# Gram strips of three key sets formed within the front's last six turns, norms made within the first triangle

## The diff under test

In turns 4 to 9 ScalarE makes one half's key blocks of sets 0 to 2 in each turn, for all 8 heads (VectorE's five of eight are left for set 3). TensorE forms the strips of these sets in two places of each turn, ScalarE copies them out, and the DMA queue stores them within the front; strips 3 and 4 of set 2 and all of set 3 come after it. Blocks and copies of these sets have places of their own in the arena. Value transposes come before the norm sums, and values are copied to `h` once that is saved. Norms and factors are called within steps 6 and 7 of `triangle(0)`, the second half's diagonal in step 5 instead of 3, the scaled keys in steps 9 to 12 instead of 4 to 7.

```diff
+        kbd_front = [cut(RINGS, [4, HG, n * CH]) for c, n in HALVES]
+        staged_front = [cut(RINGS + 2 * CH * CH * NB + SET * s, [HG, NC, CH]) for s in range(2)]
-        vt = [cut(TAIL + SET * s, [HG, NC, HD]) for s in range(2)]
+        vt = [h[:, :, :].rearrange("p n c -> p (n c)")[:, SET * s:SET * s + SET].rearrange(
+            "p (h c d) -> p h c d", h=HG, c=NC) for s in range(2)]
...
+        def gram_groups(n, gap):
+            at = n - 4 - (1 if gap == 0 else 0)
+            s, second = at // 2, at % 2
+            if at < 0 or s >= NS - 1 or n > B + 1:
+                return s, ()
+            return s, ((1,), (3, 4))[second] if gap == 0 else ((0,), (2,))[second]
...
@@ the DMA queue @@
+                if b >= 3:
+                    grams_out((b - 3) // 2, (b - 3) % 2, 2 if b % 2 else 5)
...
-            for s in range(NS):
-                grams_out(s, 0, 2)
-                grams_out(s, 1, 5)
-                if s:
-                    grams_in(s - 1, 0)
+            sp.wait_ge(gp_taken, 5 * NS - 5)
+            for s in range(NS - 1):
+                grams_in(s, 0)
+            grams_out(NS - 2, 1, 5)
+            grams_out(NS - 1, 0, 2)
+            sp.wait_ge(gp_stored[1][1], 64)
+            for s in range(NS - 2):
+                grams_in(s, 1)
             grams_in(NS - 1, 0)
-            for s in range(NS):
+            grams_out(NS - 1, 1, 5)
+            for s in range(NS - 2, NS):
                 grams_in(s, 1)
@@ ScalarE @@
-            def turn(b, prev, old):
+            def turn(b, prev, old, number=0):
                 if old is not None:
                     for n in range(3):
                         unit_in(old, n)
                 if b is not None:
                     mix_front(b)
+                gram_out(*gram_groups(number, 0), 6)
+                if 4 <= number < 2 * NS + 2:
+                    key_blocks(act, nc.scalar.mul, number - 4, range(HG)).then_inc(kbd_act, 1)
                 if old is not None:
                     for n in range(3, 6):
                         unit_in(old, n)
                     beta_out(old)
                     for n in range(6):
                         unit_out(old, n)
+                gram_out(*gram_groups(number, 1), 6)
                 if prev is not None:
                     mix_back(prev)
...
-            for e in range(2):
+            for e in range(2 * NS - 2, 2 * NS):
                 key_blocks(act, nc.scalar.mul, e, (5, 6, 7)).then_inc(kbd_act, 1)
...
+            gram_out(NS - 2, (3, 4))
+            gram_out(NS - 1, range(5))
@@ VectorE @@
-            for e in range(2, 2 * NS):
-                key_blocks(dve, V.tensor_scalar, e, range(5), ALU.mult).then_inc(kbd_ready, 1)
...
-                    if p == 0 and j == 3:
+                    if p == 0 and j == 5:
                         diagonal(1)
-                    if p == 0 and 4 <= j < 8:
-                        keys_scaled(j - 4)
+                    if p == 0 and j == 6:
+                        norms()
+                    if p == 0 and j == 7:
+                        factors()
+                    if p == 0 and 9 <= j < 13:
+                        keys_scaled(j - 9)
...
             dve.wait_ge(yt_zero, 1)
-            norms()
-            factors()
             dve.wait_ge(vt_done, 10)
             diagonal(0)
@@ TensorE @@
+            def turn(b, prev, old, coming, number=0):
                 if old is not None:
                     pe.wait_ge(x1T_ready, old.n + 2)
+                    grams_taken(number - 1, 1)
                     proj(old, range(0, 3))
                 if prev is not None:
                     project(prev)
+                grams(old, number, 0)
                 if b is not None:
                     sums(b)
                 if old is not None:
+                    grams_taken(number, 0)
                     proj(old, range(3, 7))
                 if coming is not None:
                     front(coming)
+                grams(old, number, 1)
                 if prev is not None:
                     turn_x1(prev)
...
             pe.wait_ge(taken, 7 * B)
-            for s in range(NS):
-                gram_of(s)
+            gram_of(NS - 2, (3, 4))
+            gram_of(NS - 1, range(5))
+            (the value transposes, which stood behind the norm sums)
```

More of the change, by code:

```diff
@@ L317, in vit_block @@
         kbd_ready = sem("kbd_ready")
-        kbd_used = sem("kbd_used")
         gp_done = sem("gp_done")
@@ L454, in key_blocks @@
             c, n = HALVES[half]
-            if e >= 2:
-                eng.wait_ge(kbd_used, e - 1)
+            blocks = kbd_front[half] if s < NS - 1 else kbd[half]
             k = KQ[:, s, c:c + n, :, 0, :].rearrange("p c j t -> p j c t")
             for r in heads:
-                out = kbd[half][:, :, r, :].rearrange("p j (c t) -> p j c t", t=CH)
+                out = blocks[:, :, r, :].rearrange("p j (c t) -> p j c t", t=CH)
                 last = masked(out, k, mask8[:, r, 0:1], None, *how) if how else masked(out, k, mask8[:, r, 0:1])
@@ L469, in key_rows_free, with gram_staged @@
                 eng.wait_ge(wk_done, c - KB + 1)
+        def gram_staged(s):
+            return staged_front[s % 2] if s < NS - 1 else staged[1]
+        def gram_groups(n, gap):
[4 more added lines that the diff above has]
+            return s, ((1,), (3, 4))[second] if gap == 0 else ((0,), (2,))[second]
         def rows_free(eng, c):
@@ L508, in _, with grams_out @@
             reload_x(fixed(2))
+            def grams_out(s, p, groups):
+                c, n = HALVES[p]
+                sp.wait_ge(gp_taken, 5 * s + groups)
+                for j in range(4):
+                    sp.dma_start(gram[p][4 * s + j].rearrange("h r x -> r h x"),
+                                 gram_staged(s)[32 * j:32 * j + 32, :, c:c + n].rearrange("p h c t -> p h (c t)")
+                                 ).then_inc(gp_stored[p][s % 2], 16)
             for b in range(B):
@@ L702, in _ @@
             turn(None, fixed(B - 1))
-            pool.wait_ge(kbd_used, 2 * NS)
+            pool.wait_ge(gp_done, 5 * NS)
             nc.gpsimd.memset(arena[:, R3:R3 + NC * 2 * CH * CH], 0.0).then_inc(yt_zero, 1)
@@ L793, in beta_out, with gram_out @@
                 nc.scalar.copy(bet[b.slot][0:NH, :], ps[0:NH, 6 + b.slot, 0:T]).then_inc(taken, 1)
-            def turn(b, prev, old):
+            def gram_out(s, units, bank=0):
+                if s == 2 and 0 in units:
+                    for p in range(2):
+                        act.wait_ge(gp_stored[p][0], 64)
+                for k in units:
+                    c, n = 4 * k, min(4, NC - 4 * k)
+                    act.wait_ge(gp_done, 5 * s + k + 1)
+                    nc.scalar.copy(gram_staged(s)[:, :, c:c + n, :].rearrange("p h c t -> p c h t"),
+                                   ps[:, bank + (5 * s + k) % 2, 0:n * P].rearrange("p (c h t) -> p c h t", c=n, h=HG)
+                                   ).then_inc(gp_taken, 1)
+            def turn(b, prev, old, number=0):
                 if old is not None:
@@ L817, in _ @@
             for n in range(2, B):
-                turn(fixed(n), fixed(n - 1), fixed(n - 2))
-            turn(None, fixed(B - 1), fixed(B - 2))
-            turn(None, None, fixed(B - 1))
+                turn(fixed(n), fixed(n - 1), fixed(n - 2), n)
+            turn(None, fixed(B - 1), fixed(B - 2), B)
+            turn(None, None, fixed(B - 1), B + 1)
             act.wait_ge(act_ready, 6 * B)
@@ L860, in diagonal_near @@
                 nc.scalar.activation(rr[p], rv[p], ACT.Ln).then_inc(act_step, 1)
-                act.wait_ge(act_step, p + 3)
+                act.wait_ge(act_step, 2 if p == 0 else 4)
                 nc.scalar.activation(rr[p], rr[p], ACT.Exp, scale=-0.5).then_inc(rr_near, 1)
@@ L865, in _ @@
                 o, c, n = k // 5, 4 * (k % 5), min(4, NC - 4 * (k % 5))
-                if k % 5 == 0:
-                    for p in range(2):
-                        act.wait_ge(gp_stored[p][o], 64 * (NS // 2))
+                if k == 0:
+                    act.wait_ge(h_saved, 16 * B)
                 act.wait_ge(vt_done, k + 1)
@@ L872, in _ @@
                                ).then_inc(vt_taken, 1)
+            for s in range(2, NS):
+                nc.scalar.activation(sq[s].rearrange("p c j r -> p (c j r)"),
+                                     KQ[:, s].rearrange("p c j w t -> p (c j w t)"), ACT.Square).then_inc(sq_ready, 1)
             diagonal_near(0)
+            act.wait_ge(nv_ready, 2)
+            nc.scalar.activation(ny[:, :], nv[:, :], ACT.Ln).then_inc(act_step, 1)
+            act.wait_ge(act_step, 3)
+            nc.scalar.activation(ny[:, :], ny[:, :], ACT.Exp, scale=-0.5).then_inc(nv_near, 1)
             act.wait_ge(ny_ready, 1)
@@ L1252, in keys_scaled @@
                     dve.wait_ge(kt_stored[s % 2], 64)
-                else:
-                    dve.wait_ge(vt_stored[s], 16 * (G // 2))
+                if s == 1:
```

(47 more changed lines are left out.)

## The computation

```python
q = jax.nn.silu(_short_conv(q, conv_q)); k = ...; v = ...
q = _l2norm(q); k = _l2norm(k)                  # per head, 16 channels
q = q * dk ** (-0.5)
def step(S, inp):                               # along the 257 tokens
    q_t, k_t, v_t, b_t = inp
    v_new = (v_t - jnp.einsum('bhd,bhdm->bhm', k_t, S)) * b_t[..., None]
    S = S + jnp.einsum('bhd,bhm->bhdm', k_t, v_new)
    return (S, jnp.einsum('bhd,bhdm->bhm', q_t, S))
```

## Baseline

| | |
|---|---|
| median of 3 runs | 818.64 us (815.68 to 820.3) |
| the profiled execution's own time | 816.41 us |
| its span | 814.6 us, granted TensorE clock 0.83 |
| one turn of the front, 133.18 to 153.69 us | PE 16.09, DVE 19.22, ACT 11.62 us busy |
| key blocks and strips, 202.32 to 229.29 us | PE 19.60, DVE 21.71, ACT 25.55 us busy |
| norm sums, 229.42 to 254.17 us | PE 24.75 us busy; DMA 84% busy, 191 GB/s |
| triangle(0), 268.58 to 312.46 us | DVE 43.74 us busy |
| strips to HBM | 16 stores of 144 KB and 16 of 128 KB |
| strips back | 4 loads of 576 KB (13.3 us to landing) and 4 of 512 KB (6.2 us) |
| keys and values back | 4 loads each of 544 KB (6.2 and 9.1 us to landing) |

### Its profile

The page is one execution under the profiler, slowest core; times in us unless marked ns, Lnnn a source line. Parts: engine busy times, 40 slices in busy tenths (PEclk is TensorE's granted clock), DMA queues, the critical chain, the costliest instruction groups (busy, mean ns, idle before and its releaser), DMA issues.

```text
span 814.6 us, 16846 instructions
## 1 busy us (share of the span) xinstructions
PE 584.2 (72%) x6284; PEld 418.6 (51%) x6285; DVE 429.3 (53%) x1066; ACT 315.0 (39%) x702; POOL 148.4 (18%) x181
## 2 busy tenths in 40 slices
PE   2887777764798400666687578609999999999940
PEld 2665555543698300445566467505656565656530
DVE  2598899986732999970666745831111111111116
ACT  1144555555943400867644331102333333333313
POOL 3231222210030000000610003750111111111112
PEclk9898999997875855765699675759999999999985
DMA  5110111000594576104020791231111111111127
GB/s 145 46 41 26 40 40 40 15 28 14 134 252 95 108 154 211 33 15 96 17 107 5 267 352 50 96 131 33 46 45 45 45 45 45 41 50 45 46 65 264
DMA packets 56830, 68.74 MB, mean 84 GB/s; under 512 B 7952, under 2 KB 46904, under 8 KB 56384
## 3 DMA queue, kind: packets, MB, share of 16 engines
q1 hardware_dynamic: 52160, 57.32, 25.1%
q0 software_dynamic: 3520, 9.49, 3.3%
q10 hardware_dynamic: 1088, 1.05, 0.5%
HBM read 39.60 MB, written 23.66 MB: 78 GB/s over the span
## 4 chain that ended last, share of the span: by engine, by line
PE 56%; DVE 19%; ACT 8%; issue 6%; POOL 4%; DMA 4%; ACTq 1%; SPq 1%; DVEq 0%; POOLq 0%
PE ps L1879 17%; PE ps L1894 8%; PE ps L1596 5%; DVE arena L1151 5%; DVE arena L1228 3%; PE ps L1659 3%; PE ps L1565 3%; PE ps L1814 3%; PE ps L1770 2%; PE ps L1887 2%; POOL expert_in L723 2%; ACT arena L460 2%; PE ps L1756 2%; ACTq L884 1%; PE ps L1710 1%
## 5 line engine op out<-in xcount | busy, mean ns | idle before, releaser
L1879 PE MATMUL ps<-arena 128*128 x320 | 152.0, 598 | 1.1 <-ACT arena L1011 1.1
L1512 DVE TENSOR_TENSOR pair_id<-other,arena 128x1 uint32<-128x1 f32 x40 | 6.4, 159 | 182.2 <-DMA pair_out<-arena,pair_id 182.1
L1879 PEld LDWEIGHTS ps<-arena 128*128 128x128 f32 x320 | 58.2, 192 | 43.3 <-issue 41.3
L1894 PE MATMUL ps<-arena 128*128 x320 | 75.8, 380 | 0.8 <-ACT arena L1021 0.8
L731 POOL DMA_INDIRECT pair_out<-arena,pair_id x40 | 38.5, 963 | 206.2 <-ACT arena L1026 203.1
L1151 DVE SCALAR_TENSOR_TENSOR arena<-arena,taps 128x257 f32<-128x257 f32 x144 | 64.0, 514 | 7.7 <-ACT arena L778 7.5
L1710 PE MATMUL ps<-arena 64*32 64x128 f32 (+1 forms) x1088 | 20.7, 282 | 59.8 <-DMA arena<-arena 54.9
L1894 PEld LDWEIGHTS ps<-arena 128*128 128x128 f32 x320 | 57.8, 190 | 7.7 <-issue 1.5
L1596 PE MATMUL ps<-arena 128*128 128x257 f32 x192 | 55.2, 435 | 5.5 <-ACT arena L767 5.5
L1596 PEld LDWEIGHTS ps<-arena 128*128 128x128 f32 x192 | 39.5, 216 | 18.7 <-ACT arena L767 6.7
L1710 PEld LDWEIGHTS ps<-arena 64*32 64x32 f32 x1088 | 16.4, 119 | 63.5 <-DMA arena<-arena 55.1
(11 more groups left out here) (219 smaller groups left out, 1152.1 us busy)
## 6 DMA issues: line engine op xcount, KB each, us to landing
arena<-in_W SPq DMA_DIRECT2D x24, 512.0 KB, 9.0
arena<-expert_in SPq DMA_DIRECT2D x40, 129.0 KB, 2.1
arena<-pair_out SPq DMA_DIRECT2D x8, 512.0 KB, 6.8
gram<-arena SPq DMA_DIRECT2D x16, 144.0 KB, 3.5
arena<-gram SPq DMA_DIRECT2D x4, 576.0 KB, 13.3
arena<-arena SPq DMA_DIRECT2D x16, 144.0 KB
v_rows<-arena SPq DMA_DIRECT2D x16, 136.0 KB, 3.0
k_rows<-arena SPq DMA_DIRECT2D x16, 136.0 KB, 4.1
```

The costliest lines, as they stand in the source:

```text
L1879: last = mm(ps[:, bank + j.slot, :], xsT[:, j.slot, c * P:(c + 1) * P], w[:, ds(e, 1), c, :].rearrange("p o f -> p (o f)"), start=(c == 0) ...
L1894: last = mm(ps[:, 6, 0:C], hidT[:, j.slot, f * P:(f + 1) * P], w3[:, ds(e, 1), f, :].rearrange("p o c -> p (o c)"), start=(f == 0), stop=( ...
```

## Measured

The edit saved 1.2% of the run time.

| | before | changed |
|---|---|---|
| median | 818.74 us (815.68 to 820.30) | 809.19 us (806.95 to 809.90) |
| ratio to before | | 0.9882, 95% interval 0.9843 to 0.9921 |
| the profiled execution's own time | 816.41 us | 808.71 us |
| its span, granted clock | 814.6 us, 0.830 | 806.9 us, 0.833 |

The change is faster by 1.2%, 9.5 us by the medians. It was forecast at 801 us, so about half of the gain looked for is there.

A forecast was written before the change was run, and what follows sets the result against it. The serial chain before the first triangle was taken as the bound, then the strip reloads. Starting 29 us earlier, less 5 within the triangle and 7 for reloads, nets 17 us: 801 us, range 790 to 811.

The forecast's parts named there:

- The front comes about 7 us later: Front, key blocks added on ScalarE: turns 4 to 7 lose about 0.5 us each, turns 8 and 9 1 and 4.
- The strips' reload becomes the limit of the triangle's start: Before the first triangle: about 4.3 MB at 191 GB/s, some 22 us from 212; triangle at about 240 us, 29 earlier.
- Within the triangle norms and factors add 3 us and waits perhaps 2: First triangle: norms and factors add 3 us of VectorE work, waits for sums and transposes perhaps 2 us.
- The reload of keys and values, now in front of the inverse's transfers, costs about 7 us: Behind the first triangle: later scaled keys put 8.5 us of reload issues before the inverse's transfers, costing about 7 us.
- The way to 826 us: Front: key blocks delay every turn by 5.2 us, 31 in all, giving about 826 us; slower overall had chance 0.07.

## Review

### Why the prediction was right in its direction and held the time, but 8 us too hopeful

**The main cause of the measured gain, 818.74 to 809.19 us (0.9882, interval 0.9843 to 0.9921).** The norm sums, which end at 254 us, and the work behind them stood last ahead of the first triangle. The change takes them out of the way and shortens the path of the Gram strips, which is then the limit; the triangle starts at 243.38 us against 268.58, 25.2 us earlier. Of that, 3.4 us go into a longer triangle and 15.2 us into a longer wait behind it, from the triangle's end to TensorE's restart with the inverse (33.6 against 18.3 us), where the reload of keys and values now stands ahead of half of the inverse's transfers. What is left is 25.2 - 3.4 - 15.2 = 6.6 us at that restart; the profiled spans differ by 7.7 us, the medians by 9.5 us.

With only the norms moved, the triangle started 22.2 us earlier, but it was 6.7 us longer, 3.2 of them a wait for the norm sums, and the wait behind it was 14.6 us longer: 0.9 us were left at the restart, and the kernel took 0.9980 of before's time (0.9944 to 1.0016), no gain that can be told from none. With the strips formed in the front but the norms ahead of the triangle again, the triangle started 2.8 us earlier than before, the restart came 2.6 us earlier, and the kernel took 0.9909 (0.9868 to 0.9949). Added to the moved norms, the strips in the front bring 5.6 us at the restart: the triangle starts another 3.0 us earlier and is 3.3 us shorter, as the norm sums start 5 us earlier (229.22 against 234.25 us) and nothing waits for them; the wait behind it is 0.6 us longer.

Point by point:

- *The front comes about 7 us later: half a microsecond in each of turns 4 to 7, 1 and 4 us in turns 8 and 9, which have no mixing and so no idle time on ScalarE.* The sum was right, 7.7 us (202.32 to 210.03), but with some luck: its parts were off both ways. The copy that closes a turn moved from 169.34 to 170.21 us through turn 7 and from 189.51 to 191.02 us through turn 8. So turns 4 to 7 cost 0.9 us together, turn 8 0.6 us and turn 9 6.2 us. In turns with a projection the eight key blocks fitted into the 5.29 us that ScalarE sat idle; turn 8 had idle time too, 4.18 us of it in one piece.
- *The strips' reload becomes the limit of the triangle's start: the last piece at 234 us, the triangle at 240 us, 29 us earlier.* Right in kind, 4 us too early. The last piece landed at 237.9 us. The chain there is a store of strips that took 8.13 us to land and a load that took 7.16 us; stores of that size had a median of 3.1 to 3.5 us before. Three reloads had been issued on the same queue just ahead of that store.
- *Within the triangle norms and factors add 3 us and waits perhaps 2.* The triangle grew by 3.4 us (43.9 to 47.3 us). The sums ended at 254.6 us, before step 6 asked for them, and there was no wait for them. With the norms moved alone, where the sums ended later (261.5 us), VectorE did wait 3.2 us.
- *The reload of keys and values, now in front of the inverse's transfers, costs about 7 us.* **This is the term that was mis-sized.** The mechanism was right, the size was half: 15.2 us. The forecast went by the 8.5 us of issues while they were hidden. But these issues took 12.6 us (290.92 to 303.50 us) once they stood in the way, and they could not start before the last store of keys had landed, 4.66 us after its issue and at the triangle's end. SyncE's half of the inverse was then issued 12.9 us after the triangle's end, and its issues took 16.1 us against 12.6 before. With the values' loads behind the inverse the stretch fell from 33.6 to 24.4 us, and the kernel to 0.9780 of before's time (0.9698 to 0.9861).
- *What is lost there, the queue's issuing or the bytes?* Issuing is a part. When the same four loads of values stood on ScalarE's queue in the same stretch, SyncE came to the inverse 10.2 us sooner after the triangle's end, and the stretch fell by 4.3 us, to 29.3. The Trainium skill, page "DMA: Bandwidth & Descriptors", section "Issuing engines are not separate DMA queues", says that transfers of all engines run on the same 16 DMA engines, and that issuing from several saves only sequencer time, usually small beside the transfer itself. The trace fits in that loads on another queue gave back less than loads taken out of the way (4.3 against 9.2 us); but 4.3 us was not small beside the 13.2 us that such a load took to land (median). The other 4.9 us can be the bytes, or ScalarE's issuing of the values ahead of its own half of the inverse (3.1 us); no run tells these apart.
- *The rest of the loss.* 24.4 us with the values behind the inverse is still 6.1 us more than before, and with the values gone into the triangle it was 22.8, 4.5 us more. Keys, which must land before TensorE's next stage whatever the order, are then the only reload ahead of the inverse. That they are what is left is argued from the queue's timeline; no run took them away.
- *The way to 826 us: key blocks delay every front turn by their whole 5.2 us.* It did not come about, except in turn 9.

In sum the forecast was 29 - 5 - 7 = 17 us, and the trace has 25.2 - 3.4 - 15.2 = 6.6 us at the restart. The start was put 4 us too early, the triangle's own loss 1.6 us too high, the reload 8 us too low. The time of 809.19 us lies 2 us inside the upper end of the range of 790 to 811 us. The medians differ by 3 us more than the restart does, which no term covers, so that it lies inside is partly luck.

### What to carry to other kernels

Where two chains end at one point, price each part of a change by the chain that it leaves standing, and follow the gain to the next wait: here the norms' move alone brought the triangle's start 22.2 us forward, and 0.9 us were left of it at TensorE's restart. And when work is moved later within a stage, look at what is queued behind it in order: a reload that had hidden under the stage's second half came out in front of the one transfer that the next stage waits for. Its price was more than the sum of its issue times while it was hidden: the wait behind the triangle grew by 15.2 us, against 8.5 us of issues before, as the reload had to wait for its last producer and its issues took longer (12.6 us).

### What the runs showed of the hardware

More bytes moved per microsecond with loads on two queues than on one; what makes the difference is open. Between 299 and 306 us the changed kernel loads keys and values by SyncE's queue, with half of the inverse on ScalarE's. The DMA view of 285 to 330 us, in 40 slices of 1.1 us, of the changed kernel:

```profile
DMA  6898306999999999999955555544444443000000
GB/s 109 98 155 114 62 0 121 366 253 344 376 297 276 272 275 273 273 273 279 260 182 193 189 194 194 175 78 108 100 123 122 70 85 60 12 15 0 0 0 15
```

The same view with the values' loads on ScalarE's queue in the same stretch, where both halves of the inverse are issued from 296 us on:

```profile
DMA  9778881269999999999655555555542100000000
GB/s 166 99 113 98 168 105 32 28 168 345 388 386 386 370 370 369 371 370 364 204 179 154 164 146 157 163 153 165 151 122 86 48 16 15 0 0 0 15 0 0
```

In both the engines count as 90% busy or more, but they move some 273 GB/s in one case and some 370 in the other. Both have reloads beside transfers of the inverse (SBUF to SBUF), in shares that the view does not show; whether this mix or the single queue makes the difference stays open. Behind it, with mostly the inverse left, both fall to about half busy and mostly 146 to 204 GB/s.

A single issue can take long: in the changed kernel one reload held SyncE for 3.81 us and the first transfer of the inverse for 4.34 us, against 0.51 us for the first reload of the stretch. Its chain of waits:

```profile
291.35 0.51 SPq L577
...
296.67 3.81 SPq L583
...
303.54 4.34 SPq L589
```

The norm sums (matmuls of 8 columns) took longer where the granted clock was lower: 24.75 us at 0.60 before, 25.4 us at 0.58 in the changed kernel, 27.2 us at 0.54 with only the norms moved. Time and clock multiply to 14.7 to 14.9 us in these three. TensorE counts as busy in the whole stretch, and the clock still falls in it to its lower level, 0.5, which is 1.2 GHz: before the change it was 0.94 from 229.42 to 235 us, and 0.50 from there to the end. With only the norms moved it was 0.65 from 234.25 to 241 us, and 0.50 behind that. So the runs differ in how much of the sums is done ahead of the fall; why it comes earlier in one than in another stays open.
